# A transformer block on 8 cores: another order of the tail, from the last output products to the feed-forward

## Chip, cores, metric

One Trainium2 chip, 8 cores. The cores work alone: each takes half of the rows of one of four sequences and exchanges nothing with the others. The metric is the device time in microseconds (us) of the slowest core; lower is better. A core has TensorE (PE), VectorE (DVE), ScalarE (ACT), GpSimd (POOL) and SyncE (SP, which issues the DMAs). Each runs its own list of instructions in order, and they wait for one another by semaphores.

## What is computed

For four sequences of 1024 rows of 128 numbers, in fp32:

```python
x = x + layernorm(attention(layernorm(x)))   # 16 causal heads of 64, softmax, output matrix wo
x = x + layernorm(ffn(layernorm(x)))         # wd @ (silu(wg @ x) * (wu @ x)), 384 hidden
```

A core owns every second row of a sequence, 512 rows, but needs the keys and values of all 1024.

## The kernel before

Numbers that go through TensorE are split into a high and a low fp16 part (`hi`, `lo`), and a product is the sum of high x high, low x high and high x low, so that it comes out near fp32. The high part is a copy by ACT, the low part a subtraction by DVE or POOL.

The main loop goes over 16 heads with five score tiles each. `schedule()` writes out one list, `ITEMS`, of all the work: scores `st`, scores for the row maxima `s`, values `pv`, projections and transposes `misc`, and the output product `y`. PE, ACT and POOL walk this list, DVE walks `ITEMS_DVE`, which differs at the start and end. Heads come in pairs, u = 0 to 7; the output of a pair is transposed (`misc("o", u, half)`: PE turns it, ACT writes `oT_hi`, DVE `oT_lo`) and multiplied by wo into the bank `y_ps` (`output`, L802). The list `LAST_OUT` (L163) orders the end of the attention: the transposes of the last pair for both halves of the 512 tokens, then the output products of pair 6 and of pair 7 by halves. `output` waits for the low part, then does three products for each block of 128 tokens: 12 for a pair.

The tail follows, written out by hand for each engine; half m is blocks 2m and 2m + 1 of the tokens. The first layernorm isn't applied and then normalised again: its sum `u_sum` and the variance of that sum are worked out from the moments of y and a covariance with x (`covariance`, `partial_variance`, `sum_variance`, L1174 to L1194), and POOL takes the powers -1/2 (`make_rstd`, L1291). L1387 takes two of them at once: that of y's half 1 and that of the sum's half 0. Then, for each half:

- `sums` (L1196, DVE): `shift` and `u_sum`
- `x1_norm` (L957 ACT, L1207 DVE): `x1n`, one block on each engine, after a small `bias` by DVE
- `x1_transposes` (L837, PE), `x1T_high` (L970, ACT), `x1T_low` (L1231, DVE)
- `gate_up` (L842, PE): for each of three blocks of 128 hidden numbers (hb) four products of 256 columns; there are four banks for six blocks, so block n from 4 on waits for `h_done` of block n - 4
- `silu` (L974, ACT), `gated` (L1235, DVE: `h_f`), `h_high` (L980, ACT), and the low part `h_lo`: POOL for the first `POOL_H` = 4 of the six blocks, DVE for the others (L1241, L1390)
- `down` (L855, PE) into `z_tok`, the statistics of z (DVE), POOL's power, `z_minus` (L963, ACT), `result` (L1221, DVE), which adds `x1`, and a DMA

`x1`, the residual, is made by DVE in `x1_whole` (L1216), four blocks. The order on an engine is that of the calls: PE L875 to L884, ACT L984 to L1000, DVE L1247 to L1284, POOL L1384 to L1396. `keep_warm` (L870) issues products of zeros that nobody reads, in the numbers of `KEEP_WARM`; they fill PE while it has nothing else.

Of the kernel before, what the change touches and what calls it, by code (L numbers as in the profile page):

```python
# [22 lines left out]
F32 = mybir.dt.float32  # L23
# [5 lines left out]
P = 128  # L29
# [84 lines left out]

WARM_UP = 21
WARM_BETWEEN = {(0, 1): 1, (0, 2): 1, (0, 3): 1, (1, 0): 2, (1, 1): 1, (1, 2): 1, (1, 3): 1}
KEEP_WARM = (20, 4, 1)
POOL_H = 4
K_BUFS = 3


# [5 lines left out]
def misc_items(*tasks):  # L127
    return [("misc", *task) for task in tasks]
# [31 lines left out]
LAST_SLOTS = [("slot", LAST, j) for j in range(1, NS)]  # L160
OWN = {("st", HEADS - 4, i): ("stats", i) for i in range(BLOCKS)} | {("st", HEADS - 3, 0): ("moments", 0)}
OWN_CENTRE = ("st", HEADS - 3, 2)
LAST_OUT = (misc_items(("o", PAIRS - 1, 0), ("o", PAIRS - 1, 1))  # L163
            + [("y", PAIRS - 2, 0), ("y", PAIRS - 1, 0), ("y", PAIRS - 1, 1)])
END = LAST_SCORES + misc_items(("o", PAIRS - 2, 0)) + LAST_SLOTS + LAST_OUT
END_DVE = LAST_SCORES + LAST_SLOTS + misc_items(("o", PAIRS - 2, 0)) + LAST_OUT

# [17 lines left out]
def schedule():  # L185

    at = beside()
    items, c = list(START), 2 * NM
    for n in range(NS, (HEADS - 1) * NS):
        h, j = divmod(n, NS)  # L190
        items.append(("st", h, j))
        for _ in range(2):
            if c < min(n + 1 + S_LEAD, HEADS * NM):
                items.append(("s", *divmod(c, NM)))
                c += 1
        if (h, j) in at:
            items.append(("misc", *at[h, j]))
        if (n + M_LEAD) % NS == 0:
            items.append(("misc", "m", (n + M_LEAD) // NS, 0))
        if h >= 1 and j >= 1:  # L200
            items.append(("pv", h - 1, j - 1))
        if (h, j - 2) in at and at[h, j - 2][0] == "o":
            items.append(("y", at[h, j - 2][1], 0))
    return items + END


# [18 lines left out]
def build(nc, xk, xo, wq, wk, wv, wo, wg, wu, wd, ident_in, aux_q, aux_k, key_cols, key_ones, out):  # L225
    ctx = ExitStack()

    def sb(name, shape, dt):
        return ctx.enter_context(nc.sbuf_tensor(name, shape, dt))
# [4 lines left out]
    def sem(name):  # L234
        return ctx.enter_context(nc.semaphore(name))

    with ctx:
# [57 lines left out]
        own_mv = sb("own_mv", [P, BLOCKS, 2], F32)  # L295
        own_var, twice_cov, half_var, shift, bias = (
            sb(n, [P, BLOCKS], F32) for n in ("own_var", "twice_cov", "half_var", "shift", "bias"))
        x1T_hi = sb("x1T_hi", [P, 2, TOK], F16)
        x1T_lo = sb("x1T_lo", [P, 2, TOK], F16)
        silu_f = sb("silu_f", [P, 2, HB, TOK], F32)  # L300
# [31 lines left out]
        def o_blocks(h, i0, i1):  # L332
# [32 lines left out]
            sem(n) for n in ("own_stats_done", "own_moments_done", "own_centred", "own_var_made"))  # L365
        cov_done, half_var_done, shift_done, u_done, bias_made, z_centred = (
            sem(n) for n in ("cov_done", "half_var_done", "shift_done", "u_done", "bias_made", "z_centred"))
        xn_done = sem("xn_done")

        misc_filled, misc_hi, misc_lo, m_by_dve = (  # L370
# [17 lines left out]
        def lo_count(n):  # L388

            return LOW_ORDER.index(MISC[n]) + 1  # L390
# [190 lines left out]
        def _(pe):  # L581
# [217 lines left out]
                    if j == NS - 2 and i < 2 and todo[n + 1][1] >= 2 or j == NS - 1 and n == len(todo) - 1:  # L799
                        last.then_inc(pv_done, 2)  # L800

            def output(u, half):  # L802

                pe.wait_ge(misc_lo, lo_count(misc_at("o", u, half)))
                pe.wait_ge(w_out_lo, u // 2 + 1)
                if u == 0:
                    wait_misc_out(same_bank(len(FIRST_BANKS), 5))

                for i in range(2 * half, 2 * half + 2) if u == PAIRS - 1 else range(BLOCKS):
                    o, cols = y_ps[:, i * P:(i + 1) * P], slice(i * P, (i + 1) * P)  # L810
                    mm(o, oT_hi[:, u % 2, cols], w_hi[:, 3, u, :], start=(u == 0 and i == 0), stop=False,
                       skip_group_check=True)
                    mm(o, oT_hi[:, u % 2, cols], w_lo[:, 3, u, :], start=False, stop=False, skip_group_check=True)
                    last = mm(o, oT_lo[:, u % 2, cols], w_hi[:, 3, u, :], start=False, stop=(u == PAIRS - 1),
                              skip_group_check=True)
                last.then_inc(y_done, 1)


# [4 lines left out]
            for item in ITEMS:  # L823
                if item[0] == "misc":
                    misc(*item[1:])
                elif item[0] == "s":
                    max_scores(*item[1:])
                elif item[0] == "st":
                    scores(*item[1:])
                elif item[0] == "pv":  # L830
                    values(*item[1:])
                elif item[0] == "slot":
                    last_slot(*item[1:])
                elif item[0] == "y":
                    output(*item[1:])

            def x1_transposes(m):  # L837
                pe.wait_ge(act_normed[m], 1)
# [16 lines left out]
            def down(m):  # L855

                for hb in range(HB):
                    n, wf = m * HB + hb, fT[:, 2, hb * P:(hb + 1) * P]
                    pe.wait_ge(h_hi_done, n + 1)
                    for c in range(2):  # L860
                        mm(z_tok(m)[c], h_hi[:, m, hb, c * P:(c + 1) * P], wf, start=(hb == 0), stop=False)
                    if n < POOL_H:
                        pe.wait_ge(h_lo_by_pool, n + 1)
                    else:
                        pe.wait_ge(h_lo_by_dve, n + 1 - POOL_H)
                    for c in range(2):
                        last = mm(z_tok(m)[c], h_lo[:, m, hb, c * P:(c + 1) * P], wf, start=False, stop=(hb == HB - 1))
                last.then_inc(z_ready, 1)

            def keep_warm(n):  # L870

                for _ in range(n):
                    mm(st_ps[:, 0, :], zeros[:, 0:P], zeros[:, :], start=True, stop=True)

            pe.wait_ge(f_cast, 3)  # L875
            for m in range(2):
                keep_warm(KEEP_WARM[m])
                x1_transposes(m)
            keep_warm(KEEP_WARM[2])
            for m in range(2):  # L880
                for hb in range(HB):
                    gate_up(m, hb)
            down(0)
# [3 lines left out]
        def _(act):  # L887
# [69 lines left out]
            def x1_norm(m):  # L957
# [2 lines left out]
                nc.scalar.activation(x1n[:, 2 * m, :], u_sum[:, 2 * m, :], ACT.Identity, bias=bias[:, m:m + 1],  # L960
                                     scale=rstd[:, 4 + m, 0:1]).then_inc(act_normed[m], 1)

            def z_minus(m):  # L963

                act.wait_ge(aggr_done[6 + m], 1)
                for c, s in enumerate(z_tok(m)):
                    last = nc.scalar.activation(zn[:, 2 * m + c, :], s, ACT.Identity, bias=mv[:, 6 + m, c, 0:1], scale=-1.0)
                last.then_inc(z_centred, 1)
# [13 lines left out]
                nc.scalar.copy(h_hi[:, m, hb, :], h_f[:, m, hb, :]).then_inc(h_hi_done, 1)  # L982

            x1_norm(0)  # L984
            x1_norm(1)
            x1T_high(0)
            x1T_high(1)
            silu(0, 0)
            silu(0, 1)
            silu(0, 2)  # L990
            h_high(0, 0)
            silu(1, 0)
            silu(1, 1)
            h_high(0, 1)
            silu(1, 2)
            h_high(0, 2)
            for hb in range(HB):
                h_high(1, hb)
            z_minus(0)
            z_minus(1)  # L1000

        @block.vector
        def _(dve):
# [202 lines left out]

            def x1_norm(m):  # L1207

                dve.wait_ge(rstd_done[3 if m == 0 else 5], 1)
                dve.wait_ge(u_done, m + 1)  # L1210
                ts(bias[:, m:m + 1], shift[:, 2 * m:2 * m + 1], rstd[:, 4 + m, 0:1], -1.0, ALU.mult, ALU.mult
                   ).then_inc(bias_made, 1)
                ts(x1n[:, 2 * m + 1, :], u_sum[:, 2 * m + 1, :], shift[:, 2 * m + 1:2 * m + 2], rstd[:, 4 + m, 1:2],
                   ALU.subtract, ALU.mult).then_inc(dve_normed[m], 1)

            def x1_whole(i):  # L1216

                ts(x1[:, i, :], u_sum[:, i, :], shift[:, i:i + 1], own_mv[:, i, 0:1], ALU.subtract, ALU.add
                   ).then_inc(x1_done, 1)

            def result(m):  # L1221

# [36 lines left out]
            sum_variance(0)  # L1259
            covariance(3)  # L1260
            sums(0)
            partial_variance(1)
            sum_variance(1)
            x1_norm(0)
            sums(1)
            x1_norm(1)
            x1_whole(0)
            x1_whole(1)
            x1T_low(0)
            x1_whole(2)  # L1270
            x1T_low(1)
            x1_whole(3)
            for m in range(2):
                for hb in range(HB):
                    gated(m, hb)
            for n in range(POOL_H, 2 * HB):
                h_low(n)
            for m in range(2):
                dve.wait_ge(z_ready, m + 1)
                stats(6 + m, z_tok(m))  # L1280
# [6 lines left out]
        def _(pool):  # L1287
# [86 lines left out]
            for item in ITEMS:  # L1374
                if item[0] in ("st", "end"):
# [5 lines left out]
                    if item == OWN_CENTRE:  # L1381
                        centre_own()

            make_rstd(2, 2)  # L1384
            pool.wait_ge(veps_done[3], 1)
            pool.wait_ge(veps_done[4], 1)
            gp.tensor_tensor(rstd[:, 3:5, 0:2], veps[:, 3:5, 0:2], minus_half[:, :].rearrange("p (a b) -> p a b", b=2),  # L1387
                             ALU.pow).then_inc(rstd_done[3], 1)
            make_rstd(5, 2)
            for n in range(POOL_H):  # L1390
                m, hb = divmod(n, HB)
                pool.wait_ge(h_hi_done, n + 1)
                gp.tensor_tensor(h_lo[:, m, hb, :], h_f[:, m, hb, :], h_hi[:, m, hb, :], ALU.subtract
                                 ).then_inc(h_lo_by_pool, 1)
# [69 lines left out]
```

## Time and profile before

| | us |
|---|---|
| median of 3 runs (lowest, highest) | 158.25 (158.06, 158.9) |
| the profiled execution | 158.21 |
| its span, core 3, first to last instruction | 156.4 |
| spans of the 8 cores | 155.2 to 156.4 |
| busy in the span: PE, DVE, ACT, POOL | 141.9, 134.9, 123.1, 114.8 |
| end of the last output product, core 3 | 137.66 |
| mean granted TensorE clock, 8 cores | 0.984 to 0.990 of 2.4 GHz |

The time of an execution is longer than the span of its slowest core by what lies around it, 1.8 us here. In a timeline a row gives start, length, engine, line, operation, output <- inputs with shapes, xcount, and in brackets the engine's idle time just before with what ended it. Instructions of an engine overlap a little, so a row of several is shorter than their lengths added. In the chain a row is the piece of time that the step added.

### The profile page before, as it was taken

What the parts mean: (1) busy time and instruction counts of PE and PEld (TensorE: products, weight loads), DVE (VectorE), ACT (ScalarE), POOL (GpSimd) and SP (SyncE); (2) the same over time, 40 slices, a digit from 0 to 9 for tenths busy, and PEclk for the clock granted to TensorE, in tenths of its full rate; (3) what the DMA queues carried; (4) which work ended last, traced back from release to release, by engine and by line L of the source; (5) the groups of instructions that cost most, each with busy time, mean ns of one, the idle gap of its engine ahead of it and who ended that gap; (6) DMA issues with size and microseconds to landing.
All of it is one profiled execution on the core that took longest, in us unless ns stands there. A gap on an engine that the chain in (4) does not pass through costs nothing.

```text
span 156.4 us, 5334 instructions; the slowest of 8 cores (155.2 to 156.4 us)
## 1 busy us (share of the span) xinstructions
PE 141.9 (91%) x1971; PEld 104.8 (67%) x1971; DVE 134.9 (86%) x362; ACT 123.1 (79%) x267; POOL 114.8 (73%) x167
## 2 busy tenths in 40 slices
PE   6979898899998999999999989999999999996940
PEld 2343465487767887886788777878877888752720
DVE  2788999998899898899889798979899866979883
ACT  3148889888998979996999799979979999522751
POOL 0468999999979997997899899957877962024162
PEclk9999999999999999999999999999999999999995
DMA  3889659798659753960492078007800000000001
GB/s 101 206 197 189 153 142 209 168 218 193 113 192 209 165 113 74 213 148 11 105 211 61 4 168 199 8 4 167 195 15 0 4 4 4 0 0 0 6 0 67
DMA packets 12858, 16.57 MB, mean 106 GB/s; under 512 B 1760, under 2 KB 8416, under 8 KB 12832
## 3 DMA queue, kind: packets, MB, share of 16 engines
q1 hardware_dynamic: 12688, 16.16, 45.5%
q8 instruction: 16, 0.26, 0.7%
q14 instruction: 10, 0.08, 0.2%
q10 hardware_dynamic: 144, 0.07, 0.2%
HBM read 5.60 MB, written 0.26 MB: 37 GB/s over the span
## 4 chain that ended last, share of the span: by engine, by line
PE 55%; DVE 18%; ACT 10%; issue 7%; POOL 5%; DMA 3%; POOLq 0%; DVEq 0%; ACTq 0%
PE st_ps L730 8%; PE st_ps L732 6%; PE s_ps L702 5%; PE o_ps L766 4%; PE o_ps L762 4%; PE o_ps L763 4%; DVE part_max L1096 4%; PE s_ps L704 3%; ACT p_hi L938 3%; POOL p_lo L1335 3%; DMA x_sb<-xk 3%; PE misc_ps L599 2%; PE misc_ps L600 2%; PE misc_ps L602 2%; DVE bst L1008 2%
## 5 line engine op out<-in xcount | busy, mean ns | idle before, releaser
L1335 POOL TENSOR_TENSOR p_lo<-p_f,p_hi 128x448 f16<-128x448 f32 (+1 forms) x73 | 77.1, 1075 | 11.3 <-ACT p_hi L938 11.0
L1096 DVE TENSOR_REDUCE part_max<-s_ps 128x1 f32<-128x512 f32 (+1 forms) x80 | 53.9, 684 | 0.7
L935 ACT ACTIVATE p_f<-st_ps 128x448 f32<-128x448 f32 (+1 forms) x80 | 46.5, 581 | 8.7 <-PE st_ps L733 8.3
L938 ACT ACTIVATE p_hi<-st_ps 128x448 f16<-128x448 f32 (+1 forms) x80 | 46.8, 584 | 0.0
L730 PE MATMUL st_ps<-qs_all,ks_all 128*128 128x512 f16 (+7 forms) x128 | 32.9, 285 | 1.4 <-DVE qs_all L1056 0.7
L763 PE MATMUL o_ps<-v_ext,p_hi 128*128 128x64 f16 x300 | 33.0, 193 | 0.0
L762 PE MATMUL o_ps<-v_ext,p_hi 128*128 128x65 f16 x300 | 32.9, 192 | 0.0
L766 PE MATMUL o_ps<-v_ext,p_lo 128*128 128x65 f16 x300 | 29.9, 194 | 0.0
L732 PE MATMUL st_ps<-qs_all,ks_all 65*128 65x448 f16 (+6 forms) x112 | 29.1, 273 | 0.0
L762 PEld LDWEIGHTS o_ps<-v_ext,p_hi 128*128 128x128 f16 x300 | 27.9, 98 | 1.6
L763 PEld LDWEIGHTS o_ps<-v_ext,p_hi 128*128 128x128 f16 x300 | 26.1, 97 | 2.4
L766 PEld LDWEIGHTS o_ps<-v_ext,p_lo 128*128 128x128 f16 x300 | 24.0, 97 | 0.0
L733 PE MATMUL st_ps<-qs_all,ks_all 128*128 128x64 f16 x128 | 23.5, 193 | 0.0
L702 PE MATMUL s_ps<-ks_all,qs_all 128*128 128x512 f16 (+1 forms) x64 | 20.5, 325 | 1.1 <-DVE part_max L1096 1.0
L733 PEld LDWEIGHTS st_ps<-qs_all,ks_all 128*128 128x128 f16 x128 | 12.6, 98 | 5.2
L704 PE MATMUL s_ps<-ks_all,qs_all 128*128 128x128 f16 x128 | 14.9, 218 | 0.4 <-DVE part_max L1096 0.4
L730 PEld LDWEIGHTS st_ps<-qs_all,ks_all 128*128 128x128 f16 x128 | 11.9, 97 | 3.8 <-issue 1.4
L1293 POOL TENSOR_TENSOR rstd<-veps,minus_half 128x2 f32<-128x2 f32 (+1 forms) x6 | 4.8, 807 | 12.4 <-DVE veps L1021 11.3
L1073 DVE SCALAR_TENSOR_TENSOR k_lo<-misc_ps,k_hi 128x512 f16<-128x512 f32 x13 | 9.0, 689 | 3.5 <-ACT k_hi L923 3.4
L704 PEld LDWEIGHTS s_ps<-ks_all,qs_all 128*128 128x128 f16 x128 | 9.9, 96 | 2.5 <-DVE part_max L1096 0.8
L732 PEld LDWEIGHTS st_ps<-qs_all,ks_all 65*128 65x128 f16 x112 | 10.8, 97 | 0.9
L1073 DVE SCALAR_TENSOR_TENSOR v_ext<-misc_ps,v_ext 128x512 f16<-128x512 f32 x13 | 8.9, 686 | 2.8 <-ACT v_ext L923 2.8
(220 smaller groups left out, 336.5 us busy)
## 6 DMA issues: line engine op xcount, KB each, us to landing
ks_all<-k_hi SPq DMA_DIRECT2D x14, 256.0 KB, 3.3
qs_all<-q_hi SPq DMA_DIRECT2D x14, 192.0 KB, 3.3
ks_all<-k_lo SPq DMA_DIRECT2D x14, 128.0 KB, 3.2
qs_all<-aux_q SPq DMA_DIRECT2D x3, 384.0 KB, 5.6
qs_all<-q_hi SPq DMA_DIRECT2D x14, 64.0 KB, 2.8
qs_all<-q_lo SPq DMA_DIRECT2D x14, 64.0 KB, 2.2
ks_all<-aux_k SPq DMA_DIRECT2D x3, 256.0 KB, 6.2
x_sb<-xk SPq DMA_DIRECT2D x2, 256.0 KB, 4.2
```

The source lines that it names most:

```text
L702: last = mm(o[:, 0:full * P], q[:, 0, rows], k[:, 0, t0 * P:(t0 + full) * P], start=True, stop=True)
L704: last = mm(o[:, (t - t0) * P:(t - t0 + 1) * P], q[:, 1 + t % 2, rows], k[:, 1, t * P:(t + 1) * P], start=True, stop=True)
L730: mm(o, k[:, 0, key], q[:, 0, q0:ROWS], start=True, stop=False)
L732: mm(o[:, GROUP:], k[0:HEAD + 1, 1, key], q[0:HEAD + 1, 3, q1:ROWS], start=False, stop=False)
L733: last = mm(o[:, 0:GROUP], k[:, 1, key], q[:, 3, q0:q1], start=False, stop=True)
L762: mm(o, chunk(p_hi, t), value(t)[:, HEAD:2 * HEAD + 1], start=start, stop=False)
L763: mm(o[:, 0:HEAD], chunk(p_hi, t), value(t)[:, 0:HEAD], start=False, stop=False)
L766: return mm(o, chunk(p_lo, t), value(t)[:, HEAD:2 * HEAD + 1], start=False, stop=stop)
L935: nc.scalar.activation(p_f[:, j, 0:SLOT_WIDTH[j]], scored, ACT.Exp)
L938: nc.scalar.activation(slot_part(p_hi, h, j), scored, ACT.Exp).then_inc(exp_done, 1)
L1096: nc.vector.tensor_reduce(part_max[:, h % 2, cols], s_ps[:, n % 2, 0:len(parts) * keys].rearrange("p (i k) -> p i k", k=keys), AX_X, ALU.m ...
L1335: gp.tensor_tensor(slot_part(p_lo, h, j), p_f[:, j, 0:SLOT_WIDTH[j]], slot_part(p_hi, h, j), ALU.subtract).then_inc(lo_done["pool"], 1)
```

## The change

It touches the order of the end of the attention and of the tail; no number that is computed for the output is left out.

1. `output` is split in two: `output_high` (the products with `oT_hi`, which wait for ACT's high part) and `output_low` (those with `oT_lo`). For pairs 0 to 5 one follows the other. `LAST_OUT` is rewritten.
2. PE does half 0's gate and up products ahead of half 1's transposes; ACT and DVE are put in an order to match. `KEEP_WARM` has other numbers, and its products go into another bank.
3. POOL's joint power is taken apart: sum of half 0, then y of half 1, then sum of half 1.
4. `x1_whole` goes to ACT, at the end of its work on h; POOL makes its bias `left` in one subtraction.
5. Of the six low parts of h DVE makes one (block 4, the middle one of half 1), POOL five.

```diff
-KEEP_WARM = (20, 4, 1)
-POOL_H = 4
+KEEP_WARM = (18, 4, 0, 3)
+H_LOW_DVE = 4
+H_LOW_POOL = [n for n in range(2 * HB) if n != H_LOW_DVE]
...
-LAST_OUT = (misc_items(("o", PAIRS - 1, 0), ("o", PAIRS - 1, 1))
-            + [("y", PAIRS - 2, 0), ("y", PAIRS - 1, 0), ("y", PAIRS - 1, 1)])
+HALVES = range(0, 2), range(2, 4)
+LAST_OUT = (misc_items(("o", PAIRS - 1, 0)) + [("yh", PAIRS - 2, HALVES[0])] + misc_items(("o", PAIRS - 1, 1))
+            + [("yh", PAIRS - 2, HALVES[1]), ("yl", PAIRS - 2, range(BLOCKS))]
+            + [(part, PAIRS - 1, half) for half in HALVES for part in ("yh", "yl")])
...
-            def output(u, half):
-
-                pe.wait_ge(misc_lo, lo_count(misc_at("o", u, half)))
+            def output_high(u, blocks):
+
+                pe.wait_ge(misc_hi, misc_at("o", u, blocks[0] // 2 if u == PAIRS - 1 else 0) + 1)
                 pe.wait_ge(w_out_lo, u // 2 + 1)
...
+                for i in blocks:
+                    o, part = y_ps[:, i * P:(i + 1) * P], oT_hi[:, u % 2, i * P:(i + 1) * P]
+                    mm(o, part, w_hi[:, 3, u, :], start=(u == 0 and i == 0), stop=False, skip_group_check=True)
+                    mm(o, part, w_lo[:, 3, u, :], start=False, stop=False, skip_group_check=True)
+
+            def output_low(u, blocks):
+
+                pe.wait_ge(misc_lo, lo_count(misc_at("o", u, blocks[0] // 2 if u == PAIRS - 1 else 0)))
+                for i in blocks:
+                    last = mm(y_ps[:, i * P:(i + 1) * P], oT_lo[:, u % 2, i * P:(i + 1) * P], w_hi[:, 3, u, :],
+                              start=False, stop=(u == PAIRS - 1), skip_group_check=True)
                 last.then_inc(y_done, 1)
...
-                    mm(st_ps[:, 0, :], zeros[:, 0:P], zeros[:, :], start=True, stop=True)
+                    mm(o_ps[:, :], zeros[:, 0:P], zeros[:, :], start=True, stop=True)
...
             for m in range(2):
-                keep_warm(KEEP_WARM[m])
+                keep_warm(KEEP_WARM[2 * m])
                 x1_transposes(m)
-            keep_warm(KEEP_WARM[2])
-            for m in range(2):
+                keep_warm(KEEP_WARM[2 * m + 1])
                 for hb in range(HB):
                     gate_up(m, hb)
...
+            def x1_whole(i):
+
+                act.wait_ge(mean_left, 1)
+                nc.scalar.activation(x1[:, i, :], u_sum[:, i, :], ACT.Identity, bias=left[:, i:i + 1]
+                                     ).then_inc(x1_done, 1)
...
             x1_norm(0)
+            x1T_high(0)
+            silu(0, 0)
             x1_norm(1)
-            x1T_high(0)
-            x1T_high(1)
-            silu(0, 0)
             silu(0, 1)
             silu(0, 2)
-            h_high(0, 0)
-            silu(1, 0)
-            silu(1, 1)
-            h_high(0, 1)
-            silu(1, 2)
-            h_high(0, 2)
+            x1T_high(1)
+            for hb in range(HB):
+                h_high(0, hb)
+            for hb in range(HB):
+                silu(1, hb)
             for hb in range(HB):
                 h_high(1, hb)
+            for i in range(BLOCKS):
+                x1_whole(i)
...
             sums(0)
+            x1_norm(0)
             partial_variance(1)
             sum_variance(1)
-            x1_norm(0)
+            x1T_low(0)
             sums(1)
             x1_norm(1)
-            x1_whole(0)
-            x1_whole(1)
-            x1T_low(0)
-            x1_whole(2)
+            for hb in range(HB):
+                gated(0, hb)
             x1T_low(1)
-            x1_whole(3)
-            for m in range(2):
-                for hb in range(HB):
-                    gated(m, hb)
-            for n in range(POOL_H, 2 * HB):
-                h_low(n)
+            for hb in range(HB):
+                gated(1, hb)
+            h_low(H_LOW_DVE)
...
-            pool.wait_ge(veps_done[3], 1)
-            pool.wait_ge(veps_done[4], 1)
-            gp.tensor_tensor(rstd[:, 3:5, 0:2], veps[:, 3:5, 0:2], minus_half[:, :].rearrange("p (a b) -> p a b", b=2),
-                             ALU.pow).then_inc(rstd_done[3], 1)
+            make_rstd(4, 2)
+            make_rstd(3, 2)
             make_rstd(5, 2)
-            for n in range(POOL_H):
+            pool.wait_ge(shift_done, 2)
+            gp.tensor_tensor(left[:, :], own_mv[:, :, 0], shift[:, :], ALU.subtract).then_inc(mean_left, 1)
+            for n in H_LOW_POOL:
```

PE at the end of the attention, with the semaphores that a row waits for: `o_n` is the last pair's output before it is turned, the bank `st_ps` takes half 1's transposes. Before:

```order
L586 MATMUL misc_ps<-ident,o_n 128x128 [waits o_done,m_by_dve,misc_hi]
L586 MATMUL misc_ps<-ident,o_n 128x128
L586 MATMUL st_ps<-ident,o_n 128x128 [waits o_done,exp_done]
L586 MATMUL st_ps<-ident,o_n 128x128
L811 MATMUL y_ps<-w_hi,oT_hi 128x128 [waits w_out_lo,misc_lo]
L813 MATMUL y_ps<-w_lo,oT_hi 128x128
L814 MATMUL y_ps<-w_hi,oT_lo 128x128
```

And now:

```order
L591 MATMUL misc_ps<-ident,o_n 128x128 [waits o_done,m_by_dve,misc_hi]
L591 MATMUL misc_ps<-ident,o_n 128x128
L816 MATMUL y_ps<-w_hi,oT_hi 128x128 [waits w_out_lo,misc_hi]
L817 MATMUL y_ps<-w_lo,oT_hi 128x128
L816 MATMUL y_ps<-w_hi,oT_hi 128x128
L817 MATMUL y_ps<-w_lo,oT_hi 128x128
L591 MATMUL st_ps<-ident,o_n 128x128 [waits o_done,exp_done]
L591 MATMUL st_ps<-ident,o_n 128x128
```

Four high products of pair 6 moved between the two halves' transposes, and the first of them waits for ACT's count `misc_hi`, no longer for DVE's `misc_lo`.

DVE from half 0's sums to the hidden values. Before:

```order
L1204 SCALAR_TENSOR_TENSOR u_sum<-y_ps,rstd,xoc 128x128 x2
L1185 TENSOR_SCALAR half_var<-mv,rstd,twice_cov 128x1 x2
L1193 TENSOR_SCALAR veps<-half_var,rstd,own_var 128x1 x2
L1211 TENSOR_SCALAR bias<-shift,rstd 128x1
L1213 TENSOR_SCALAR x1n<-u_sum,shift,rstd 128x128
L1200 TENSOR_SCALAR shift<-mv,rstd 128x1 x2
L1204 SCALAR_TENSOR_TENSOR u_sum<-y_ps,rstd,xoc 128x128 x2
L1211 TENSOR_SCALAR bias<-shift,rstd 128x1
L1213 TENSOR_SCALAR x1n<-u_sum,shift,rstd 128x128
L1218 TENSOR_SCALAR x<-u_sum,shift,own_mv 128x128 x2
L1233 TENSOR_TENSOR x1T_lo<-misc_ps,x1T_hi 128x256
```

And now:

```order
L1220 SCALAR_TENSOR_TENSOR u_sum<-y_ps,rstd,xoc 128x128 x2
L1227 TENSOR_SCALAR bias<-shift,rstd 128x1
L1229 TENSOR_SCALAR x1n<-u_sum,shift,rstd 128x128
L1201 TENSOR_SCALAR half_var<-mv,rstd,twice_cov 128x1 x2
L1209 TENSOR_SCALAR veps<-half_var,rstd,own_var 128x1 x2
L1244 TENSOR_TENSOR x1T_lo<-misc_ps,x1T_hi 128x256
L1216 TENSOR_SCALAR shift<-mv,rstd 128x1 x2
L1220 SCALAR_TENSOR_TENSOR u_sum<-y_ps,rstd,xoc 128x128 x2
L1227 TENSOR_SCALAR bias<-shift,rstd 128x1
L1229 TENSOR_SCALAR x1n<-u_sum,shift,rstd 128x128
L1249 SCALAR_TENSOR_TENSOR h_f<-s_ps,silu_f 128x256 x2
L1249 SCALAR_TENSOR_TENSOR h_f<-st_ps,silu_f 128x256
```

Half 0's `x1n` moved ahead of half 1's variance, half 0's `x1T_lo` ahead of half 1's `shift` and sums, and the sums x are gone from this queue.

ACT in the tail. Before:

```order
L960 ACTIVATE x1n<-u_sum,bias,rstd 128x128 x2
L972 CAST x1T_hi<-misc_ps 128x256 x2
L977 ACTIVATE silu_f<-s_ps 128x256 x2
L977 ACTIVATE silu_f<-st_ps 128x256
L982 CAST h_hi<-h_f 128x256
L977 ACTIVATE silu_f<-st_ps 128x256
L977 ACTIVATE silu_f<-s_ps 128x256
L982 CAST h_hi<-h_f 128x256
L977 ACTIVATE silu_f<-s_ps 128x256
L982 CAST h_hi<-h_f 128x256 x4
```

And now:

```order
L970 ACTIVATE x1n<-u_sum,bias,rstd 128x128
L988 CAST x1T_hi<-misc_ps 128x256
L993 ACTIVATE silu_f<-s_ps 128x256
L970 ACTIVATE x1n<-u_sum,bias,rstd 128x128
L993 ACTIVATE silu_f<-s_ps 128x256
L993 ACTIVATE silu_f<-st_ps 128x256
L988 CAST x1T_hi<-misc_ps 128x256
L998 CAST h_hi<-h_f 128x256 x3
L993 ACTIVATE silu_f<-st_ps 128x256
L993 ACTIVATE silu_f<-s_ps 128x256 x2
L998 CAST h_hi<-h_f 128x256 x3
L976 ACTIVATE x<-u_sum,left 128x128 x4
```

Half 0's transposed input and first Silu moved ahead of half 1's `x1n`; the high parts of h come by halves, and the sums x stand behind them.

## Rows read from the trace of the kernel before

**Rows 1.** The chain that ended last, core 3: start us, us, what.

```profile
135.41 0.69 DVE oT_lo L1073
...
140.69 1.02 POOL rstd L1387
...
149.73 1.25 DVE h_lo L1245 x2
```

**Rows 2.** Timeline of PE, core 3: start us, us, line, operation, [idle before <-releaser].

```profile
1.18 6.58 PE L821 MATMUL s_ps<-zeros 128*128 128x512 f16 x21 [1.18 <-DVE zeros L1028]
...
135.63 0.41 PE L586 MATMUL st_ps<-ident,o_n 128*128 128x128 f32 x2
136.14 0.23 PE L811 MATMUL y_ps<-w_hi,oT_hi 128*128 128x128 f16 x1
...
137.44 0.22 PE L814 MATMUL y_ps<-w_hi,oT_lo 128*128 128x128 f16 x1
137.49 4.48 PE L873 MATMUL st_ps<-zeros 128*128 128x512 f16 x20
143.39 0.44 PE L586 MATMUL misc_ps<-ident,x1n 128*128 128x128 f32 x2 [1.42 <-ACT x1n L960]
...
145.44 0.28 PE L851 MATMUL s_ps<-x1T_hi,fT 128*128 128x256 f16 x1
...
151.21 0.28 PE L867 MATMUL misc_ps<-fT,h_lo 128*128 128x128 f16 x2
```

**Rows 3.** Timeline of ACT, core 3.

```profile
136.08 0.38 ACT L923 ACTIVATE oT_hi<-st_ps 128x256 f16<-128x256 f32 x1
...
144.18 0.49 ACT L960 ACTIVATE x1n<-u_sum,bias,rstd 128x128 f32<-128x128 f32 x1 [0.84 <-DVE bias L1211]
...
146.09 0.82 ACT L977 ACTIVATE silu_f<-s_ps 128x256 f32<-128x256 f32 x2 [0.52 <-PE s_ps L852]
...
148.69 1.32 ACT L982 CAST h_hi<-h_f 128x256 f16<-128x256 f32 x4
...
152.59 0.63 ACT L967 ACTIVATE zn<-misc_ps,mv 128x128 f32<-128x128 f32 x2 [0.26 <-DVE mv L1015]
```

**Rows 4.** Timeline of DVE, core 3.

```profile
136.50 0.42 DVE L1073 SCALAR_TENSOR_TENSOR oT_lo<-st_ps,oT_hi 128x256 f16<-128x256 f32 x1
137.69 0.50 DVE L1008 BATCH_NORM_STATS2 bst<-y_ps 128x6 f32<-128x128 f32 x2 [0.77 <-PE y_ps L814]
...
140.92 0.60 DVE L1204 SCALAR_TENSOR_TENSOR u_sum<-y_ps,rstd,xoc 128x128 f32<-128x128 f32 x2
...
142.98 0.33 DVE L1200 TENSOR_SCALAR shift<-mv,rstd 128x1 f32<-128x1 f32 x2
...
145.61 0.42 DVE L1233 TENSOR_TENSOR x1T_lo<-misc_ps,x1T_hi 128x256 f16<-128x256 f32 x1
...
150.90 0.29 DVE L1008 BATCH_NORM_STATS2 bst<-o_ps 128x6 f32<-128x128 f32 x1
...
151.78 0.49 DVE L1008 BATCH_NORM_STATS2 bst<-misc_ps 128x6 f32<-128x128 f32 x2
...
153.64 0.61 DVE L1227 SCALAR_TENSOR_TENSOR out_sb<-zn,rstd,x 128x128 f32<-128x128 f32 x2 [0.20 <-POOL rstd L1293]
```

**Rows 5.** Timeline of POOL, core 3.

```profile
142.77 0.70 POOL L1293 TENSOR_TENSOR rstd<-veps,minus_half 128x2 f32<-128x2 f32 x1 [1.06 <-DVE veps L1193]
...
148.59 2.10 POOL L1393 TENSOR_TENSOR h_lo<-h_f,h_hi 128x256 f16<-128x256 f32 x3 [0.21 <-ACT h_hi L982]
```

**Rows 6.** Groups by line and form, core 3, from 133 us on: busy us, mean ns.

```profile
L1218 DVE TENSOR_SCALAR x<-u_sum,shift,own_mv 128x128 f32<-128x128 f32 x4 | 1.3, 341 | 0.0
...
L1245 DVE TENSOR_TENSOR h_lo<-h_f,h_hi 128x256 f16<-128x256 f32 x2 | 1.2, 661 | 0.5 <-ACT h_hi L982 0.5
```

**Rows 7.** Stretches, core 3: us, busy PE, PEld, DVE, ACT, POOL, then PEclk, DMA, GB/s.

```profile
141.90:143.40 1.50, 0.08 (x2) 0.01 (x1) 1.46 (x9) 0.49 (x1) 0.63 (x1) 1.00 0.00 0
...
151.80:152.00 0.20, 0.00 (x0) 0.00 (x0) 0.20 (x3) 0.20 (x2) 0.05 (x1) 0.50 0.00 0
```

More of the change, by code:

```diff
@@ L202, in schedule @@
         if (h, j - 2) in at and at[h, j - 2][0] == "o":
-            items.append(("y", at[h, j - 2][1], 0))
+            items += [(part, at[h, j - 2][1], range(BLOCKS)) for part in ("yh", "yl")]
     return items + END
@@ L297, in build @@
             sb(n, [P, BLOCKS], F32) for n in ("own_var", "twice_cov", "half_var", "shift", "bias"))
+        left = sb("left", [P, BLOCKS], F32)
         x1T_hi = sb("x1T_hi", [P, 2, TOK], F16)
@@ L367, in build @@
             sem(n) for n in ("cov_done", "half_var_done", "shift_done", "u_done", "bias_made", "z_centred"))
+        mean_left = sem("mean_left")
         xn_done = sem("xn_done")
@@ L807, in output @@
                     wait_misc_out(same_bank(len(FIRST_BANKS), 5))
[L809 to L815, printed above, removed]
+                for i in blocks:
[7 more added lines that the diff above has]
+                              start=False, stop=(u == PAIRS - 1), skip_group_check=True)
                 last.then_inc(y_done, 1)
@@ L833, in _ @@
                     last_slot(*item[1:])
-                elif item[0] == "y":
-                    output(*item[1:])
+                elif item[0] == "yh":
+                    output_high(*item[1:])
+                elif item[0] == "yl":
+                    output_low(*item[1:])
             def x1_transposes(m):
@@ L861, in down @@
                         mm(z_tok(m)[c], h_hi[:, m, hb, c * P:(c + 1) * P], wf, start=(hb == 0), stop=False)
-                    if n < POOL_H:
-                        pe.wait_ge(h_lo_by_pool, n + 1)
+                    if n == H_LOW_DVE:
+                        pe.wait_ge(h_lo_by_dve, 1)
                     else:
-                        pe.wait_ge(h_lo_by_dve, n + 1 - POOL_H)
+                        pe.wait_ge(h_lo_by_pool, H_LOW_POOL.index(n) + 1)
                     for c in range(2):
@@ L1207, in x1_norm @@
             def x1_norm(m):
-                dve.wait_ge(rstd_done[3 if m == 0 else 5], 1)
+                dve.wait_ge(rstd_done[4 + m], 1)
                 dve.wait_ge(u_done, m + 1)
@@ L1214, in x1_norm @@
                    ALU.subtract, ALU.mult).then_inc(dve_normed[m], 1)
-            def x1_whole(i):
-                ts(x1[:, i, :], u_sum[:, i, :], shift[:, i:i + 1], own_mv[:, i, 0:1], ALU.subtract, ALU.add
-                   ).then_inc(x1_done, 1)
             def result(m):
```

## The prediction, made before the changed kernel was run

> **What bounds the kernel now.** I read the chain that ended last first, because only what is on it can move the end. From 135.4 us on it hops between engines that are each mostly idle for the chain's purposes: a low part on DVE, a power on POOL, two low parts of the hidden values on DVE [rows 1]. So this tail of 21 us is bound by hand-overs and by the order in each queue, not by a full engine. Then I read the timelines of the tail, one engine at a time [rows 2 to 5], and take from each when a step starts, how long it takes, and what it was waiting for. All times are those of core 3 in the one profiled execution, 158.21 us (its span is 156.4); the median of the runs shown is 158.25 us, 0.04 higher, so I subtract from 158.21 and forecast the median with it. One measurement of this kernel can tell about 0.5%, 0.79 us, from no change.
>
> I call the two halves of the 512 tokens 0 and 1. x1n, x1T, h are the feed-forward's normalised input, its transpose and its hidden values; "high" and "low" are the two fp16 parts of a number.
>
> **Output products (PE).** Today all 24 products of the last two pairs start at 136.14, when DVE has written the low part of pair 6 (135.41 + 0.69 = 136.10 [rows 1]). They run 0.0565 us apart (136.14 to 137.44 in 23 steps), the last ends at 137.66 [rows 2], and the statistics start at 137.69 [rows 4]. After the change the high products need only ACT's high part. Eight of the 24, the high ones of pair 6, are done by about 136.14; 14 follow: 14 x 0.0565 = 0.79, to 136.93. Only the last two, low products of half 1, wait longer, for its low part (136.50 + 0.42 = 136.92 [rows 4], behind its high part at 136.08 [rows 3]). With 0.05 for the hand-over they start at 136.97 and 137.03 and end at 137.25. Added is one queue position: four high products now stand ahead of the transposes of half 1 on PE, which start at 135.63 [rows 2]. DVE, ACT and POOL have no other source then, so every bit of delay there goes through to the end. The bounds are 0 (the four fit between the transposes of half 0 and the operand of half 1) and 4 x 0.0565 = 0.23. I take 0.05, as half 0's transposes are issued some 0.2 before 135.63. Statistics at 137.33: **0.36 us gained** (0.18 to 0.41). The six earlier pairs get the same split but lie in a PE stream that does not wait in front of them: nothing.
>
> Below I keep the old clock (statistics at 137.69) and subtract the 0.36 at the end.
>
> **Half 0 first (DVE, POOL, ACT).** The joint power at 140.69 took 1.02 [rows 1]; a power of two columns takes 0.70 [rows 5], so the one for half 0 is there at 141.39, before its sums end (140.92 + 0.60 = 141.52 [rows 4]). In half 1 of the trace nothing stood between the sums and ScalarE's x1n: shift at 142.98 [rows 4], x1n at 144.18 [rows 3], 1.20; the sums begin 0.24 behind the shift, so sums to x1n take 0.96. Half 0's x1n then starts at 140.92 + 0.96 = 141.88. From x1n to the low part of x1T half 1 had a free way too: 144.18 to 145.61, 1.43; then 0.42 and 0.05. Half 0's first gate product: 141.88 + 1.90 = 143.78, against 145.44 now [rows 2]. That is 1.66 us earlier, but it is not what ends last.
>
> **Half 1 (the half that ends last).** Its shift and sums are now queued on DVE behind half 0's x1T low part, which waits for ScalarE until 143.31; that part lets the next instruction start 0.34 later, 143.65. Its x1n starts at 143.65 + 1.20 = 144.85, 0.67 later than now. On ScalarE two Silus stand between it and half 1's high part: 144.85 + 0.40, then two at 0.31 (four copies take 1.32 [rows 3], so three steps of 0.31) is 145.86, just when the transposes are ready. On DVE three gated products stand ahead of the low part of x1T; the third waits for the second of these Silus and holds it about 0.05. Half 1's first gate product: 144.85 + 1.43 + 0.05 + 0.47 = 146.80. Today it is the 13th of a stream that starts at 145.44 at 0.11 each, 146.76. **The half that ends last does not start earlier.**
>
> What it gains is empty queues. Products to Silu take 0.65 (145.44 to 146.09 [rows 2, 3]), blocks are 0.44 apart: the third Silu starts at 146.80 + 0.88 + 0.65 = 148.33. Silu 0.39, gate 0.42, copy 0.40 and 0.07 for hand-overs: last high part at 149.61, today 148.69 + 1.32 = 150.01 [rows 3]. The three copies of half 0 that ScalarE now has ahead of Silu of half 1 end at about 147.1, before that Silu's input at 147.45.
>
> The low parts come next. Today DVE makes the last two one behind the other (1.25 [rows 1]) and only then takes half 0's statistics (150.90) and half 1's (151.78). Now DVE makes one, from 149.34, 0.66 [rows 6], and half 0's statistics with what follows take 0.88: half 1's can start at 150.87. POOL makes the other two: it starts 0.08 behind the copy that ends at 149.02, and takes 0.70 each (three in 2.10 [rows 5]): 150.50. The last two products start 0.06 later and end after 0.28 [rows 2]: 150.84, DVE at 150.87. Both ways meet there: **151.78 - 150.87 = 0.91 us gained.** What follows (a power, the result, the DMA of 153.64 and on [rows 4]) keeps its length.
>
> That POOL takes a low part over rests on 0.70 beside VectorE's 0.66, rows of the same shape. Here a rule speaks against the change. The Trainium skill, GPSIMD Engine Reference, Engine selection, gives elementwise work to VectorE and calls GpSimd about twice as slow for two inputs. By it, an estimate of 2 x 0.66 each would end the two at 149.10 + 2.64 = 151.74, and the sum would be 158.2; the rows of this shape do not agree with it, and I go by them.
>
> **Moved at no cost.** The sums x: four of 0.34 on DVE [rows 6] become four on ScalarE, which the trace doesn't show from SBUF with one pointer. Bounds: 0.27 apart like two zn in 0.63, or 0.49 each like x1n [rows 3]. ScalarE is free for them at about 149.5, so they end between 150.7 and 151.5; queued behind them is zn of half 0, which must start by 151.45 so that its result (0.61 [rows 4]) is out of the way of half 1's at 152.73. Cover: POOL's last power. If it is gone, they cost up to 0.1. The subtraction "left" on POOL (between nothing and 1.02) runs from 144.0, POOL's next input comes at 146.5. Fill-in products: 18 instead of 20 at 0.216 end some 1.0 us ahead of the transposes. The hole was 1.42.
>
> **Sum:** 158.21 - 0.36 - 0.91 = 156.94, forecast **156.9 us**. By its bounds (the four products 0 to 0.23, the hold 0 to 0.2, x 0 to 0.1, POOL and DVE meeting within 0.2) 156.6 to 157.3.
>
> **Rivals.** (1) *Half 1 slips.* It now passes three queues it did not pass: DVE behind a wait, ScalarE behind Silu, DVE behind three gates. If the Silus run as their first pair does (0.82 [rows 3]) and a full gate (0.42) is paid ahead of x1T, it is 0.2 + 0.37 later: 157.5, and with the 0.23 of the products 157.7. For it: each of these waits is decided by under 0.1 us. Against: DVE's and ScalarE's steps have room behind 146.80. (2) *TensorE's clock falls, and the kernel is slower.* The tail has more holes: 1.0 us ahead of the transposes, about 0.4 ahead of half 1's gate products. Price: at the start 21 warm-up products took 6.58 us where 20 fill-ins took 4.48 [rows 2], so at the lower of the two levels (1.2 against 2.4 GHz) a product takes twice as long. If the fall comes ahead of half 0's products, transposes lose 0.25 twice, half 0's twelve products 1.28 and half 1's 1.3: 156.9 + 3.1 = 160.0. It decides only if it falls before about 146.8; later it costs a few tenths. For it: the granted clock stood at 0.50 0.3 us after the last products. Against: it stayed at 1.00 through a stretch with 0.08 busy of 1.50 [rows 7]. The Trainium skill, TensorE: Matmul & The Clock Gate, Part 1, says that the array runs at half rate by default and falls back when idle; by that rule a thinner tail risks 160.0, and the trace agrees with the two levels, but not with a fall in a hole of this size. (3) *POOL's low parts stretch beside DVE*, to the dearest of POOL's operations here, 1.02 [rows 1]: two end at 149.10 + 2.04 = 151.14, 0.64 later than I have them, 157.6. The three of rows 5, beside DVE's own, speak against it.
>
> **How the numbers follow.** Forecast 0.70; rival 1 0.20; rival 2 0.04; rival 3 0.04; still faster, 0.02. The range to rival 1 and the low bound less 0.1 is **156.5 to 157.8**. Faster by over 0.5% (below 157.46): nearly all of 0.70, 0.07 of rival 1, and 0.02, together 0.78. Within 0.5%: the rest of rival 1, rival 3 and a little of the forecast, 0.18. Slower: rival 2, 0.04.
>
> **What would show it.** Right: statistics some 0.36 earlier than the transposes alone explain, half 0's gate products about 1.7 us ahead of today's, half 1's within 0.1 of today's when both are counted from the statistics, the last copy on ScalarE 0.4 and the statistics of z for half 1 0.9 earlier so counted. Wrong: a stretch of PE at 0.50 before the last gate product; the powers or x1T's low part waiting on a queue that I took as free; zn waiting on the sums x.

## The result and the profile after the change

The changed kernel took **157.21 us** (median; 156.96 to 157.37) against 158.25 (158.06 to 158.9): ratio 0.9919, 95% interval 0.9898 to 0.994, 1.04 us faster. The time lies inside the range given, 0.3 above the forecast. At most one execution of each kernel was in a slower state, with a lower clock on one die's cores or a time over 1.5% longer; the ratios leave it out, the medians below do not.

The profiled execution took 157.21 us (span 155.4, slowest core 5). Cores start the tail up to 1.5 us apart, so I count each step from a core's own first statistics of y: 137.47 here, 137.69 in [rows 4]. So counted, a step starts within 0.04 us on all eight cores of a run; the exceptions are the run without fill-ins, and the last result on one core of the kernel before and of run 9, which is 0.16 later (see the end). What lies ahead I measure from the reciprocal for the last head's first half to these statistics: 3.15 us before, 2.77 after, **0.38 gained**. From the statistics to the result of half 1: 15.95 before [rows 4], 15.17 after (152.64 - 137.47), **0.78 gained**. Together 1.16; the mean span of the eight cores fell by 1.16 (155.83 to 154.67).

VectorE after the change, core 5 (start us, us, line, operation, [idle before <-releaser]):

```profile
137.47 0.49 DVE L1024 BATCH_NORM_STATS2 bst<-y_ps 128x6 f32<-128x128 f32 x2 [0.38 <-PE y_ps L823]
...
147.62 0.43 DVE L1249 SCALAR_TENSOR_TENSOR h_f<-st_ps,silu_f 128x256 f32<-128x256 f32 x1 [1.12 <-ACT silu_f L993]
...
149.10 0.69 DVE L1256 TENSOR_TENSOR h_lo<-h_f,h_hi 128x256 f16<-128x256 f32 x1 [0.17 <-ACT h_hi L998]
149.71 0.28 DVE L1024 BATCH_NORM_STATS2 bst<-o_ps 128x6 f32<-128x128 f32 x1
...
150.22 0.25 DVE L1031 BATCH_NORM_AGGREGATE mv<-bst 128x2 f32<-128x6 f32 x2
...
150.69 0.50 DVE L1024 BATCH_NORM_STATS2 bst<-misc_ps 128x6 f32<-128x128 f32 x2
...
152.64 0.61 DVE L1238 SCALAR_TENSOR_TENSOR out_sb<-zn,rstd,x 128x128 f32<-128x128 f32 x2 [0.40 <-POOL rstd L1300]
```

TensorE: half 0's first gate product, half 1's, and the last low products. Then ScalarE: half 1's copies, the sums x, zn of half 0.

```profile
143.56 0.28 PE L862 MATMUL s_ps<-x1T_hi,fT 128*128 128x256 f16 x1
...
146.56 0.28 PE L862 MATMUL st_ps<-x1T_hi,fT 128*128 128x256 f16 x1 [0.31 <-DVE x1T_lo L1244]
...
150.37 0.28 PE L878 MATMUL misc_ps<-fT,h_lo 128*128 128x128 f16 x2
```

```profile
148.36 1.01 ACT L998 CAST h_hi<-h_f 128x256 f16<-128x256 f32 x3
149.27 1.28 ACT L976 ACTIVATE x<-u_sum,left 128x128 f32<-128x128 f32 x4
150.51 0.37 ACT L983 ACTIVATE zn<-o_ps,mv 128x128 f32<-128x128 f32 x1
```

GpSimd: the two low parts of half 1 it makes, one by one, and the last power.

```profile
148.84 0.67 POOL L1400 TENSOR_TENSOR h_lo<-h_f,h_hi 128x256 f16<-128x256 f32 x1 [0.51 <-ACT h_hi L998]
...
149.46 0.85 POOL L1400 TENSOR_TENSOR h_lo<-h_f,h_hi 128x256 f16<-128x256 f32 x1
...
151.75 0.78 POOL L1300 TENSOR_TENSOR rstd<-veps,minus_half 128x2 f32<-128x2 f32 x1 [0.30 <-DVE veps L1037]
```

Three things to see. Half 1's gate products stand at 9.09 from the statistics, no earlier than before (9.07), as forecast; the gain comes behind them. The two low parts on GpSimd are the same operation on the same shape, and take 0.67 and 0.85; VectorE's takes 0.69. And the last power takes 0.78, not 0.70.

### The profile page after: what moved, and what is told of

Its sections match the earlier page's. It is cut to its first block, busy times and chain, and to the rows that moved or that the text cites. A ratio compares the mean times of both kernels' runs of the same rounds, so it can differ in the third digit from the quotient of the medians.

```text
span 155.4 us, 5336 instructions; the slowest of 8 cores (153.9 to 155.4 us)
## 1 busy us (share of the span) xinstructions
PE 142.1 (91%) x1971; PEld 104.8 (67%) x1971; DVE 133.2 (86%) x357; ACT 124.7 (80%) x271; POOL 116.0 (75%) x170
## 4 chain that ended last, share of the span: by engine, by line
PE 48%; DVE 17%; ACT 12%; POOL 10%; issue 7%; DMA 3%; POOLq 1%; DVEq 0%; ACTq 0%
PE st_ps L735 7%; POOL p_lo L1342 6%; PE st_ps L737 5%; ACT p_hi L948 4%; PE s_ps L707 4%; PE o_ps L771 4%; PE o_ps L767 4%; PE o_ps L768 4%; DVE part_max L1112 3%; ACT p_f L945 3%; DMA x_sb<-xk 3%; PE s_ps L709 2%; PE misc_ps L591 2%; DVE bst L1024 2%; PE misc_ps L604 2%
## 5 line engine op out<-in xcount | busy, mean ns | idle before, releaser
L1300 POOL TENSOR_TENSOR rstd<-veps,minus_half 128x2 f32<-128x2 f32 (+1 forms) x8 | 6.3, 790 | 12.4 <-DVE veps L1037 10.2
```

## The experiments

Twelve runs, eleven other kernels and the change once more, were made in three groups, each on one chip with the kernel before beside it; ratios compare within a group. A "..." in a code cut stands for lines left out. The times of the steps are exact enough to tell 0.05 us, the medians are not, so the verdicts rest on "statistics to result". That stretch was 15.95 for the kernel before and 15.16 for the change.

**1. The output products alone** (the kernel before with the high products ahead), and **2. the tail alone** (the change with the old `output`).

```diff
...
-            items.append(("y", at[h, j - 2][1], 0))
+            items += [(part, at[h, j - 2][1], range(BLOCKS)) for part in ("yh", "yl")]
...
```

> The kernel before with the output products split and reordered as in the change, and nothing else. Theory (the two gains are separate and add up): DVE's first statistics of y come 2.77 us after DVE's reciprocal for the last head's first half, as in the changed kernel, instead of 3.15; the stretch from these statistics to the last result stays at 15.95; time 158.25 - 0.37 = 157.9. Rival (the gain of the split is swallowed by the later chain, since something else there is late anyway): 158.25.

> The changed kernel with the output products of before. Theory: reciprocal to statistics 3.15 again, statistics to last result 15.17 as in the changed kernel, time 157.21 + 0.37 = 157.6. Rival (the orders of the tail need the earlier statistics): the stretch is longer than 15.17 and the time near 158.2.

Measured: products alone 158.09 us, ratio 0.9973 (0.9959 to 0.9988), 2.76 to the statistics, 15.94 behind them. Tail alone 157.81, 0.9958 (0.9941 to 0.9975), 3.15 and 15.16. The two gains are separate and simply add up.

**3. The low parts split as before**, 4 to GpSimd and 2 to VectorE.

```diff
-H_LOW_DVE = 4
+H_LOW_DVE = [4, 5]
...
```

> The changed kernel with DVE making the low parts of the last two hidden blocks, as before, and POOL four. Theory (the shared low parts are worth 0.5 of the tail's gain): DVE takes the statistics of z 0.6 us later, statistics to last result 15.7, time 157.7. Rival (half 0 first carries the tail's gain, and which engine makes the last low part doesn't matter because POOL and DVE slow each other): 15.2, 157.2.

Measured: 157.35 us, 0.9932 (0.9908 to 0.9957); 15.30. The split is worth 0.14, far less than I gave it: VectorE's second low part ends at 12.64 from the statistics, GpSimd's of the change at 12.84. Giving GpSimd the last low part makes it later; what is gained is that VectorE starts half 0's statistics 0.34 earlier. Of this 0.22 reach half 1's statistics, and 0.08 go back: with this split the last power takes 0.70, in the change 0.78. VectorE's two low parts in this run (shortest, median and longest in ns), the longer one beside a low part on GpSimd, the shorter one with GpSimd idle:

```profile
L1256 DVE TENSOR_TENSOR h_lo<-h_f,h_hi x2: 410/548/685, 148.8 to 149.4; 128x256 f16<-128x256 f32 x2
```

**4. The sums x back on VectorE**, behind half 1's x1T, where it waits 1.12 us in the change.

```diff
             x1T_low(1)
+            for i in range(BLOCKS):
+                x1_whole(i)
             for hb in range(HB):
                 gated(1, hb)
...
```

> The changed kernel with the four sums x back on DVE, behind the low part of half 1's transposed input, where DVE waits 1.12 us for ScalarE; the subtraction on POOL goes. Theory (moving them was free and brings nothing): four at 0.26 to 0.34 fit in the wait, statistics to last result 15.17 within 0.1, time 157.2. Rival (taking 1.1 us off DVE is part of the gain): the gates of half 1 start late and the time is 157.5 or more. Second rival (ScalarE's four sums cost the changed kernel something at zn): 15.05 and 157.1.

Measured: 157.81 us, 0.9962 (0.9946 to 0.9978); 15.84, 0.68 lost where I expected none. VectorE and GpSimd in this stretch (timelines, core 1), then the four sums by line (shortest, median and longest in ns):

```profile
146.77 2.24 DVE L1226 TENSOR_SCALAR x<-u_sum,shift,own_mv 128x128 f32<-128x128 f32 x4
148.94 0.41 DVE L1246 SCALAR_TENSOR_TENSOR h_f<-st_ps,silu_f 128x256 f32<-128x256 f32 x1
```

```profile
146.75 1.92 POOL L1397 TENSOR_TENSOR h_lo<-h_f,h_hi 128x256 f16<-128x256 f32 x3 [2.87 <-ACT h_hi L992]
```

```profile
L1226 DVE TENSOR_SCALAR x<-u_sum,shift,own_mv x4: 334/706/727, 146.8 to 148.7; 128x128 f32<-128x128 f32 x4
```

The sums took 0.34 each in [rows 6], with GpSimd idle beside them. Here three run beside GpSimd's three low parts and take some 0.7 each; the fourth, after GpSimd has ended, takes 0.334. Together they take 2.24, where VectorE's wait was 1.12, and half 1's first gated product on VectorE comes 11.11 from the statistics, not 10.15.

**5. The halves together again** on TensorE, VectorE and ScalarE (here ScalarE), all else as in the change.

```diff
...
             x1_norm(0)
+            x1_norm(1)
             x1T_high(0)
+            x1T_high(1)
             silu(0, 0)
-            x1_norm(1)
...
```

> The changed kernel with PE, DVE and ScalarE taking the two halves together again as before (both transposes, then all gates; ScalarE's copies of half 0 between the Silus of half 1); the low parts 5 and 1, the sums x on ScalarE and the powers apart stay as changed. Theory (half 0 first is worth 0.4 of the tail's gain, by emptying ScalarE's queue ahead of half 1, not by starting half 1 earlier): half 1's first gate product within 0.15 of the changed kernel's when counted from the statistics of y, ScalarE's last copy 0.4 later, time 157.6. Rival (half 0 first brings nothing, all of the tail's gain is the low parts): 157.2.

Measured: 159.22 us, 1.0011 (0.9987 to 1.0035); 16.24, 1.08 lost. Half 1's first gate product comes at 9.36, 0.27 later than in the change, and the last copy ends 0.70 later; I had expected 0.15 at most and 0.4. This run mixes three causes: the halves are together; with the powers apart, VectorE waits 0.51 for half 1's and x1n of both halves is 0.29 later than in the kernel before; and GpSimd's five low parts queue up (the last ends at 13.92). It does not price "half 0 first" alone; run 9 does.

**6. No fill-in products.**

```diff
-KEEP_WARM = (18, 4, 0, 3)
+KEEP_WARM = (0, 0, 0, 0)
```

> The changed kernel without the products of zeros in the tail. By the forecast's price for TensorE's lower clock (2 x 0.25 for transposes, 1.28 and 1.3 for the two halves' products): the granted clock is 0.50 from before half 0's transposes on, and the time is 157.2 + 3.1 = 160.3. Rival (ScalarE and POOL bound the tail, so that a half as fast PE hides): below 158.2.

Measured: 160.36 us, 1.0083 (1.0055 to 1.0111). The result comes some 1.36 later than in the change on three cores and 2.4 to 2.7 later on five. Stretches of core 3, one of the five (us, PE busy, PEclk, DMA, GB/s):

```profile
138.00:142.00 4.00, 0.18 (x3) 1.00 0.00 0
142.00:144.00 2.00, 0.66 (x2) 0.68 0.00 0
144.00:146.00 2.00, 1.43 (x7) 0.50 0.00 0
146.00:152.00 6.00, 5.08 (x29) 0.50 0.01 4
```

TensorE had 0.18 us of work in the stretch ahead of the one in which the granted clock falls from 1.00 to 0.50 (2.4 to 1.2 GHz); it stays there through the gate products of both halves. On the three cores it is back at 1.00 ahead of half 1's. In the change PEclk was 1.00 in each stretch from 137.0 to 150.7. So my rival 2 is real and the fill-ins are what keeps it away. Its price of 3.1 lies above the 2.4 to 2.7 of the five cores.

**7. Half 1's sums ahead of half 0's x1T and gates**, TensorE and ScalarE in an order to match, with VectorE making low parts 1 and 4.

```diff
...
             partial_variance(1)
             sum_variance(1)
+            sums(1)
             x1T_low(0)
-            sums(1)
             x1_norm(1)
-            for hb in range(HB):
-                gated(0, hb)
+            gated(0, 0)
             x1T_low(1)
...
```

> A version meant to be faster than both: half 1's shift and sums ahead of half 0's low part of x1T on DVE, half 1's x1n ahead of the first Silu, its transposes behind the first gate block, and DVE takes a second low part, of block 1, in its wait. Theory (half 1's start and then ScalarE's queue set the end): half 1's first gate product 0.5 to 0.7 earlier from the statistics, last copy 0.25 to 0.35 earlier, time 156.9. Rival (ScalarE's queue of 18 operations already sets the end, a second low part on DVE only adds): 157.2 or more.

Measured: 157.24 us, 0.9898 (0.9868 to 0.9928), in a group whose kernel before had 159.21; 14.78. Half 1's first gate product moves from 9.09 to 8.44 and the last copy's end from 11.90 to 11.57, both as expected; 0.38 reaches the end. What the order and what VectorE's second low part is worth, this run does not part.

**8. The joint power again** (halves as in the change).

```diff
...
-            make_rstd(4, 2)
-            make_rstd(3, 2)
...
+            gp.tensor_tensor(rstd[:, 3:5, 0:2], veps[:, 3:5, 0:2], ...
```

> The changed kernel with POOL's joint power of before (half 1 of y and half 0's sum in one, 1.02). Theory (half 0's power was not on the path by more than 0.1: DVE's sums end about then): half 0's bias 0.06 later, everything behind it 0.06 later, time 157.3. Rival (taking the powers apart is a real part of the gain): 0.3 later, 157.5.

Measured: 157.54 us, 0.9912 (0.9882 to 0.9942); 15.28, 0.12 lost, between my 0.06 and the rival's 0.3: VectorE's bias waits 0.22 for the power, x1n starts at 4.30, not 4.18.

**9. The sums on ScalarE, halves together.** The kernel before with the output products' order and the sums x moved; joint power, 4 low parts to GpSimd and 2 to VectorE.

```diff
...
-            x1_whole(0)
-            x1_whole(1)
             x1T_low(0)
-            x1_whole(2)
             x1T_low(1)
-            x1_whole(3)
...
```

> The kernel before with the output products' order of the change, and with the sums x on ScalarE behind its last copy (with the subtraction for them on GpSimd); the halves stay together, the powers of half 0 stay joint, the low parts stay split 4 to GpSimd and 2 to VectorE. My theory: with the halves together the four sums on VectorE lie in its waits for ScalarE and beside an idle GpSimd (four of 0.34), so taking them away is worth 0.0 to 0.1: statistics of y to the last result 15.85 to 15.95, against 15.94 with the sums on VectorE. Half 0 first then carries what is left to 15.30 (the run with the 4 to 2 split), about 0.55 to 0.65. Rival: the sums hold VectorE up also with the halves together, and moving them is worth 0.3 or more: 15.65 or less, and half 0 first is worth under 0.4.

Measured: 158.2 us, 0.9986 (0.9965 to 1.0007); 15.95, as with the sums on VectorE. So moving the sums is worth nothing while the halves stay together. Half 0 first, with the powers apart and the fill-ins that go with it, is the step from 15.95 to run 3's 15.30: 0.65, of which the powers apart are 0.12 by run 8.

**10. VectorE's low part with one operand in SBUF.** The hidden values of block 4 are written over their own gate product in PSUM.

```diff
+        def h_of(n):
+            return ffn_bank(n)[:, 0:TOK] if n == 4 else h_f[:, n // HB, n % HB, :]
...
-                tt(h_lo[:, m, hb, :], h_f[:, m, hb, :], h_hi[:, m, hb, :], ALU.subtract).then_inc(h_lo_by_dve, 1)
+                tt(h_lo[:, m, hb, :], h_of(n), h_hi[:, m, hb, :], ALU.subtract).then_inc(h_lo_by_dve, 1)
```

> The change, with the hidden values of the one block whose low part VectorE makes (the second of half 1) written over their own gate product in PSUM, so that this low part has one operand in SBUF and not two; nothing else differs. Theory A (VectorE's and GpSimd's low parts, each with two operands in SBUF, exclude each other: 0.41 becomes 0.69 on the one, 0.67 becomes 0.85 on the other): VectorE's low part takes 0.41 to 0.44, GpSimd's last 0.67, the last products come 0.18 earlier (12.72 from the statistics of y), the statistics of z for half 1 at 13.04, the last result at 14.98, and the time is 0.15 to 0.2 us lower than the change's. Theory B (these durations are the operations' own, whatever runs beside them): 0.66 to 0.69 and 0.85 again, last result 15.16, the same time within 0.05.

Measured: 156.92 us, 0.9902 (0.9867 to 0.9937); 14.98, 0.18 less than the change. (The medians differ by 0.38, more than the 0.15 to 0.2 I expected; they scatter too much to tell the two apart.) The low parts (shortest, median and longest in ns), here and in the change's repeat of the same group (run 12):

```profile
L1403 POOL TENSOR_TENSOR h_lo<-h_f,h_hi x5: 668/668/669, 146.4 to 149.5; 128x256 f16<-128x256 f32 x5
L1259 DVE TENSOR_TENSOR h_lo<-s_ps,h_hi x1: 425/425/425, 149.1 to 149.1; 128x256 f16<-128x256 f32 x1
```

```profile
L1400 POOL TENSOR_TENSOR h_lo<-h_f,h_hi x5: 668/669/851, 146.6 to 149.6; 128x256 f16<-128x256 f32 x5
L1256 DVE TENSOR_TENSOR h_lo<-h_f,h_hi x1: 690/690/690, 149.3 to 149.3; 128x256 f16<-128x256 f32 x1
```

VectorE falls from 690 to 425 ns and GpSimd's longest from 851 to 669, though GpSimd's own instruction was not touched. PSUM is not faster of itself: in run 3 VectorE's second low part, both operands in SBUF and GpSimd idle, took 410. Theory A holds to 0.01 us in every step that it names.

**11. Runs 7 and 10 together**, and **12. the change once more.**

> The order with half 1's sums ahead of half 0's x1T and gates, and VectorE's low part of half 1 from PSUM as in the run above. Theory A: GpSimd's last low part ends 0.15 to 0.18 earlier than without PSUM, 12.30 from the statistics of y; the statistics of z for half 1 are then held by VectorE's own queue as much as by the products, 12.68 to 12.72 (12.84 without), and the last result at 14.60 to 14.66 (14.78 without): 0.5 us under the change. Theory B: 14.78, 0.38 under the change.

> The change itself once more, beside the others on one chip: statistics of y to the last result 15.16, and a ratio to the kernel before of 0.990 to 0.994.

Measured: run 11 156.75 us, 0.9892 (0.986 to 0.9923), 14.64, the earliest of all; run 12 157.30, 0.9919 (0.9887 to 0.9951), 15.16. Run 11 is 0.55 lower in the median and 0.52 in the stretch: the version to keep.

## Why the prediction was right, and where it was not

- **Output products.** Forecast 0.36, measured 0.38, alone as well as with the rest (run 1). Right in mechanism and size.
- **Half 1 does not start earlier; its queues are emptier.** From the statistics, forecast and measured: x1n 4.19 and 4.18 (half 0), 7.16 and 7.15 (half 1); half 1's first gate product 9.11 and 9.09; last copy's end 11.92 and 11.90. Half 0's first gate product comes at 6.09, where forecast, 1.66 earlier than before. Right, and rival 1 (half 1 slips) did not come.
- **The low parts.** GpSimd's end was forecast at 12.81 and came at 12.84, the statistics of z for half 1 at 13.18 and 13.22: 0.87 gained, not 0.91. The sum held, but a term of it was read wrongly. I took 0.66 for VectorE and 0.70 for GpSimd as durations of the operation; both are means over instances that ran free and instances held up by the other engine's work. The two that make up the 661 ns of [rows 6] took 437 and 885, and of the three behind 2.10 in [rows 5] one took 851. That I held rows 5 against rival 3 (GpSimd's low parts stretch beside VectorE) was wrong: the stretch was in the row. It came to 0.18 on one instruction, not to rival 3's 0.64. That the sum held is luck in part: VectorE's one low part fell beside GpSimd's and took 0.69, near the mean that I had, where run 10's takes 0.42.

  The kernel before, its two low parts on VectorE by line:

```profile
L1245 DVE TENSOR_TENSOR h_lo<-h_f,h_hi x2: 437/661/885, 149.7 to 150.1; 128x256 f16<-128x256 f32 x2
```

  Free of each other they take 0.41 to 0.44 on VectorE and 0.67 on GpSimd, 1.5 to 1.6 times as long. By that the rule I had set aside (the Trainium skill, GPSIMD Engine Reference, Engine selection: about twice as slow) is nearer than the near-equal cost that I read from means.
- **Where the tail's gain comes from** I did not have. My text puts it on two things behind the gates, 0.40 at the last copy and the rest at the split. The runs put 0.65 on half 0 first, 0.12 of it the powers apart (run 9 to run 3, run 8), and 0.14 on the split (run 3). Half 0 first also lets GpSimd make half 0's low parts early, so that it is free for half 1's.
- **"Moved at no cost": the sums x.** As a cost on ScalarE this held: 1.28 for four, and zn of half 0 starts at 150.51, 0.04 behind its input (150.22 + 0.25). As a gain it was missed: with half 0 first, leaving them on VectorE loses 0.68 (run 4); with the halves together it loses nothing (run 9). The new order, its split of the low parts included, with the sums on VectorE is 0.11 better than the old (run 4), the old order with the sums on ScalarE 0.00 (run 9), both together 0.78: the earlier low parts on GpSimd fall on just the time in which VectorE would make the sums.
- **"What follows keeps its length."** It did not: 1.94 from the statistics of z for half 1 to its result, 1.86 before. The whole difference is the last power, 0.78 for 0.70. This took 0.08 of the 0.87.
- **Rival 2's price.** The fall did not come in the change. That a product takes twice as long at the lower level is right, but not by the figures I gave for it: the 21 warm-up products in 6.58 lie at both levels, so that they come to only 1.4 times the 20 in 4.48. One by one in the same trace they start 0.43 apart up to 4.99 us and 0.22 apart from there on.

By the terms above the sum is 0.38 + 0.87 - 0.08 = 1.17 where the forecast had 1.27 off its profile. The medians differ by 1.04; the 0.1 between is less than the runs of one kernel scatter.

## What to carry to other kernels

A mean over two instances is not a duration: where one operation takes two lengths, look at what another engine does beside the longer one. Before work is moved onto GpSimd or into VectorE's holes, see that their instructions with operands in SBUF do not fall together; an operand left in PSUM can part them for nothing. Count a step in two moves by runs of each alone and both, since a move that is worth nothing alone may be what makes the other pay.

## What the runs showed of the hardware

- **VectorE and GpSimd hold each other up.** A 128x256 subtraction with both operands in SBUF takes 0.41 on VectorE and 0.67 on GpSimd alone, 0.66 to 0.89 and 0.82 to 0.85 when it comes while the other is at one; with one operand in PSUM, VectorE's takes 0.42 beside a working GpSimd, and GpSimd's 0.67. VectorE's 128x128 sums, with one tensor and two pointers in SBUF, take 0.33 to 0.35 alone and 0.70 to 0.73 beside GpSimd. The Trainium skill, SBUF — State Buffer, Who interferes with whom, says that the two engines share a pair of SBUF ports under an exclusive lock, taken by VectorE instructions with two SBUF inputs (against a GpSimd instruction that reads SBUF) or in a two-port mode, and that the later one waits for the whole of the other. For the low parts the runs agree that the operands decide (run 10) and that either engine can be the one held; what makes the sums of run 4 wait, no run changed; that the later one waits for the whole of the other they do not show, as the first sum of run 4 was delayed by 0.39 behind a low part that began 0.02 ahead of it and took 0.67.
- **The last power's length.** It takes 0.70 on core 3 of the kernel before and 0.86 on core 0, where VectorE's result of half 0 starts 0.05 ahead of it in both, and 0.78 in the change, where the result starts 0.13 ahead. The two trade: on every core of every run VectorE's first instruction for that result takes 0.38 where the power takes 0.70, and 0.35 where it takes 0.78 or 0.86. The power always runs beside that result, which has two operands in SBUF, so the same hold is likely; no run parted the two, and it stays open. The power for half 1's sum, in the kernel before, takes 0.70 on five cores and 0.85 on three, beside the same x1n on VectorE; nothing waits for that difference.
